# A gated cross-attention block on one core: first keys transposed on TensorE, roots by logarithm and a Newton step, early scores, token mixing on GpSimd

## The edit

- Head: the first keys are not multiplied in transposed form. VectorE scales the untransposed tiles of batch 0, TensorE transposes them, ScalarE copies them out; the memory line is skipped for this batch. Constants come in four loads instead of nineteen, the first load of context is split, and 44 matmuls on the identity run at the start.
- Roots of the keys: ScalarE's logarithm and exponential, then a Newton step of five small GpSimd operations, instead of GpSimd's power. The line is written from a 32x32-block transpose by VectorE.
- Scores 0 to 3 of the next batch are issued between the `pv` products of this one; the first maximum is begun at the end of the pass.
- Token mixing: ScalarE writes four scaled copies instead of three; the sums and the final sum are on GpSimd.
- In the last batch both query halves of `pv` run interleaved, in two PSUM banks.
- The order of steps on all five engines is new, and all context and key loads are on the queue of SyncE.

```diff
-KEY_PARTS = ((0, 6), (6, KT))
+EARLY = 4
+KEY_PARTS = ((0, EARLY), (EARLY, KT))
+RAW_AHEAD = 3
+FIRST_TILES = 6
+CLOCK_UP = 44
...
 # TensorE
+            def keep_clock_up():
+                for _ in range(CLOCK_UP):
+                    nc.tensor.matmul(n_ps[:, 0:P], ident[:, :], ident[:, :], start=True, stop=True, skip_group_check=True)
+
+            def transpose_first_keys():
+                for n, (lo, hi) in enumerate(KEY_PARTS):
+                    pe.wait_ge(keys_scaled, n + 1)
+                    for i in range(lo, hi):
+                        last = transpose(s_ps[2 + i // 4][:, (i % 4) * P:(i % 4 + 1) * P], probs[1][:, i, 0:D], i % 4 == 0)
+                        if i % 4 == 3 or i == KT - 1:
+                            last.then_inc(keys_transposed, 1)
...
-                for i in range(0, 2):
-                    do(scores, b, i)
-                for n in range(11, KT):
-                    do(pv, prev, 0, n)
-                for i in range(2, 6):
+                for i in range(EARLY, 6):
                     do(scores, b, i)
                 do(transpose_y, old)
-                for i in range(6, 8):
-                    do(scores, b, i)
+                do(scores, b, 6)
                 do(queries, nxt)
-                for i in range(8, 10):
+                for i in range(7, 10):
                     do(scores, b, i)
                 do(receptance_and_key, old)
...
                 for n in range(BANKS):
                     do(shift_scores, b, n)
-                for n in range(0, 4):
-                    do(pv, b, 0, n)
                 do(transpose_queries, nxt)
-                for n in range(4, 8):
+                if nxt.known and nxt.n == 0:
+                    transpose_first_keys()
+                for n in range(0, 3):
                     do(pv, b, 0, n)
                 do(value, old)
-                for n in range(8, 11):
+                for i in range(EARLY):
+                    do(scores, nxt, i)
+                    for n in range(3 + 2 * i, 5 + 2 * i):
+                        do(pv, b, 0, n)
+                        if ends:
+                            pv(b, 1, n - 3)
+                for n in range(3 + 2 * EARLY, KT):
                     do(pv, b, 0, n)
+                    if ends:
+                        pv(b, 1, n - 3)
...
 # ScalarE
-            def logarithms(c):
-                nc.scalar.activation(log_rstd[p][:, :], rstd[p][:, 0:KT], ACT.Ln).then_inc(logs_done, 1)
+            def roots(c):
+                nc.scalar.activation(log_var[:, :], of_tiles(st, SQUARES)[:, 0:KT], ACT.Ln, bias=eps[:, :],
+                                     scale=1.0 / D).then_inc(logs_done, 1)
+                act.wait_ge(logs_done, c.upto(1, 1))
+                nc.scalar.activation(first_rstd[:, :], log_var[:, :], ACT.Exp, scale=-0.5).then_inc(roots_done, 1)
...
-                nc.scalar.activation(y_t[:, 1:1 + SQ], half_ps, ACT.Copy)
-                nc.scalar.activation(part_k[:, :], half_ps, ACT.Copy, scale=column(MUK))
-                nc.scalar.activation(part_r[:, :], half_ps, ACT.Copy, scale=column(MUR)).then_inc(y_evac, 1)
+                for rest, part, mu, other in ((rest_k, part_k, MUK, REST_K), (rest_r, part_r, MUR, REST_R)):
+                    nc.scalar.activation(rest[:, 1:1 + SQ], half_ps, ACT.Copy, scale=column(other))
+                    nc.scalar.activation(part[:, :], half_ps, ACT.Copy, scale=column(mu)).then_inc(y_evac, 1)
...
-                do(begin_tops, b)
-                do(normalise_x1, old)
-                do(logarithms, b)
                 do(copy_y, old)
                 do(queries, nxt)
                 do(gate_and_relu, old)
                 do(zero_half, b)
                 do(copy_top_rows, b)
-                for n in range(0, 6):
+                for n in range(0, 3):
                     do(exponentials, b, n)
                 do(copy_queries, nxt)
-                for n in range(6, KT):
+                for n in range(3, KT):
                     do(exponentials, b, n)
+                do(normalise_x1, prev)
+                if nxt.known and nxt.n == 0:
+                    copy_first_keys()
+                do(begin_tops, nxt)
+                do(roots, new)
...
 # GpSimd
+                nc.gpsimd.tensor_tensor(to[:, :], rest[:, 0:SQ], part[:, :], ALU.add).then_inc(mixed, 1)
...
-                do(combine, nxt)
+                do(newton, nxt)
+                do(mix, old, 0)
+                do(mix, old, 1)
+                do(value_columns, nxt)
+                do(query_bias, nxt)
                 do(residual_with_bias, prev)
-                do(query_bias, nxt)
+                do(query_roots, new)
                 do(root, prev, 0)
                 do(root, prev, 1)
+                do(final, old)
...
 # VectorE
+                nc.vector.tensor_tensor(probs[1][:, tiles, 0:D], raw[0][:, tiles, 0:D],
+                                        rstd[0][:, tiles].unsqueeze(2).broadcast_to([P, tiles.stop - tiles.start, D]),
+                                        ALU.mult).then_inc(keys_scaled, 1)
...
+                nc.vector.transpose(rstd_t[:, :], rstd[c.parity][:, :]).then_inc(rstd_turned, 1)
...
+                do(read_values, prev, 0)
                 do(maximum, b, 1)
-                do(read_values, prev, 0)
                 do(maximum, b, 2)
+                    do(turn_rstd, nxt)
                 do(maximum, b, 3)
-                do(mix, old, 0)
                 do(maximum, b, 4)
-                do(mix, old, 1)
+                do(statistics_x, new)
...
-                do(statistics, new, range(3, 6))
-                do(normalise_keys, nxt, 0)
+                do(statistics, new, range(3, 5))
                 do(read_values, prev, 1)
                 do(plus_b3, prev)
                 do(statistics_o, prev)
                 do(centre_o, prev)
-                do(statistics, new, range(6, PAIRS))
+                    do(normalise_keys, nxt, 0)
                 do(add_residual, prev)
                 do(statistics_x1, prev)
+                    do(normalise_keys, nxt, 1)
                 do(shift_x1, prev)
+                do(statistics, new, range(5, PAIRS - 1))
                 do(gated_value, old)
-                do(final, old)
```

More of the change, by code:

```diff
@@ L63, in run_pipeline @@
 def run_pipeline(engine, iteration):
-    first, last = LAG, B - AHEAD
+    first, last = LAG, 10
     assert (last - first) % 4 == 0
@@ L114, in build @@
         w_t = sb("w_t", [P, 3, D])
-        w3_bc, b3_bc = sb("w3_bc", [P, D]), sb("b3_bc", [P, D])
-        w4_raw, b4_raw = sb("w4_raw", [P, D]), sb("b4_raw", [P, D])
+        late_bc = sb("late_bc", [P, 4, D])
+        w3_bc, b3_bc, w4_raw, b4_raw = (late_bc[:, i, :] for i in range(4))
+        w3_half = sb("w3_half", [P, D])
         w4_bc, b4_bc = sb("w4_bc", [P, D]), sb("b4_bc", [P, D])
@@ L164, in build, with u_at @@
         half_ps = s_ps[BANKS - 1][:, SQ:2 * SQ]
-        u_ps = n_ps[:, 0:DV]
+        def u_at(c, t):
+            return s_ps[0][:, 0:DV] if c.known and c.n == B - 1 and t == 1 else n_ps[:, 0:DV]
         consts_in = sem("consts_in")
@@ L181, in build @@
         stats_done = sem("stats_done")
+        x_stats_done = sem("x_stats_done")
+        x_root = sem("x_root")
+        logs_done = sem("logs_done")
+        roots_done = sem("roots_done")
         combined = sem("combined")
-        logs_done = sem("logs_done")
+        keys_scaled = sem("keys_scaled")
+        keys_transposed = sem("keys_transposed")
+        rstd_turned = sem("rstd_turned")
         keys_done = sem("keys_done")
@@ L277, in store @@
                 sp.dma_start(out_tiles[c.n], result[c.parity][:, :, :]).then_inc(stored[c.parity], 16)
[L279 to L295, removed]
             def iteration(b):
                 nxt, new, old = b.shift(1), b.shift(2), b.shift(-2)
-                if b.known and b.n == -1:
-                    load_late_constants()
+                if b.known and b.n == -AHEAD:
+                    load_first_raw()
                 do(load_queries, new)
[L302 to L305, removed]
+                if nxt.known and nxt.n == 0:
+                    no_line_for_first()
+                else:
+                    do(write_line, nxt)
+                    do(read_rows, nxt)
+                if not (new.known and new.n == 0):
+                    do(load_keys, new)
+                do(load_raw, b.shift(RAW_AHEAD))
                 do(store, old)
@@ L316, in _ @@
             nc.gpsimd.memset(minus_half[:, :], -0.5).then_inc(pool_consts, 1)
-            nc.gpsimd.memset(y_t[:, 0:1], 0.0).then_inc(pool_consts, 1)
+            nc.gpsimd.memset(eps[:, :], EPS).then_inc(pool_consts, 1)
+            nc.gpsimd.memset(rest_r[:, 0:1], 0.0)
+            nc.gpsimd.memset(rest_k[:, 0:1], 0.0).then_inc(pool_consts, 1)
             nc.gpsimd.memset(top_cols[:, :, :, :].rearrange("p t g c -> p (t g c)"), 0.0).then_inc(pool_consts, 1)
             nc.gpsimd.memset(zeros[:, :], 0.0).then_inc(pool_consts, 1)
```

(111 more changed lines are left out.)

199 lines of the change are left out of this document (121 added, 78 removed).

## The computation

```python
x = x + tanh(g_xattn) * attn(layernorm(x), ctx, ctx)
#   attn: q = LN(query, w1, b1); k = LN(key, w2, b2); v = LN(value, w3, b3)
#         LN(softmax(q @ k.T / inv_scale) @ v, w4, b4)
x = x + tanh(g_ffn) * ffn(layernorm(x))
#   ffn:  x_prev = rows shifted down by one, first row zero
#         xr = mu_r * x + (1 - mu_r) * x_prev;  xk = mu_k * x + (1 - mu_k) * x_prev
#         sigmoid(xr @ Wr.T) * (square(relu(xk @ Wk.T)) @ Wv.T)
```

## The kernel as it stood

| what | value |
|---|---|
| median time | 368.85 us |
| profiled execution: its own time, its span | 370.93 us, 369.1 us |
| busy: PE / DVE / ACT / POOL | 279.5 / 262.6 / 188.3 / 129.4 us (76 / 71 / 51 / 35%) |
| granted TensorE clock, mean over the span | 0.948 |
| granted clock 345 to 357 us, 357 to 369 us | 0.64, 0.50 |
| maxima's transposes begin, two batches one after the other | 120.48 us, 139.49 us |
| VectorE's first step waits for the constants' loads | 16.9 us |
| one exponential (ACT, L643), one 128x256 sum on GpSimd (L373) | 488 ns, 728 ns |
| one mixing step on VectorE (L898, 128x256) | 526 to 533 ns |

### One profiled run, no edit

The page is one execution under the profiler, slowest core; times in us unless marked ns, Lnnn a source line. Parts: engine busy times, 40 slices in busy tenths (PEclk is TensorE's granted clock), DMA queues, the critical chain, the costliest instruction groups (busy, mean ns, idle before and its releaser), DMA issues.

```text
span 369.1 us, 6370 instructions
## 1 busy us (share of the span) xinstructions
PE 279.5 (76%) x1712; PEld 234.2 (63%) x1712; DVE 262.6 (71%) x630; ACT 188.3 (51%) x499; POOL 129.4 (35%) x203
## 2 busy tenths in 40 slices
PE   0012889888889797989897979888888889899633
PEld 0012668777777676777776868777777777777522
DVE  0164566879797979797888887788878796875241
ACT  0030161656565656556565745474656565756413
POOL 1041441352526171717070716244343526212010
PEclk9999969999999999989999998999999989999665
DMA  7937618261717171727272634536372703000000
GB/s 227 164 113 214 207 47 265 78 204 46 249 61 242 61 241 72 228 92 226 94 226 95 204 117 118 202 102 218 83 237 64 244 13 81 29 15 2 14 5 24
DMA packets 47554, 48.22 MB, mean 131 GB/s; under 512 B 5297, under 2 KB 43441, under 8 KB 47537
## 3 DMA queue, kind: packets, MB, share of 16 engines
q10 hardware_dynamic: 29184, 27.27, 23.5%
q1 hardware_dynamic: 18352, 20.76, 18.9%
HBM read 45.81 MB, written 2.20 MB: 130 GB/s over the span
## 4 chain that ended last, share of the span: by engine, by line
PE 61%; issue 13%; DVE 13%; ACT 8%; DMA 2%; POOL 2%; ACTq 1%; DVEq 0%; POOLq 0%
PE n_ps L473 23%; PE s_ps L425 22%; PE s_ps L408 6%; ACT probs L643 5%; DVE tops L801 4%; PE n_ps L516 3%; PE s_ps L448 3%; DVE mixed_r L898 2%; DVE joined L807 2%; DVE joined L813 2%; PE n_ps L485 2%; PE s_ps L527 1%; DMA rstd_rows<-rstd_line 1%; POOL rstd L353 1%; PE n_ps L513 1%
## 5 line engine op out<-in xcount | busy, mean ns | idle before, releaser
L473 PE MATMUL n_ps<-raw,probs 128*128 128x130 f32 (+1 forms) x832 | 127.6, 295 | 21.8 <-ACT probs L643 20.4
L473 PEld LDWEIGHTS n_ps<-raw,probs 128*128 128x128 f32 (+1 forms) x832 | 114.3, 203 | 35.7 <-ACT probs L643 27.9
L425 PE MATMUL s_ps<-q,keys_t 128*128 128x256 f32 x416 | 105.4, 389 | 6.5 <-DVE keys_t L788 6.2
L425 PEld LDWEIGHTS s_ps<-q,keys_t 128*128 128x128 f32 x416 | 75.5, 196 | 15.1 <-issue 6.5
L388 POOL TENSOR_SCALAR ve<-st 128x2 f32<-128x2 f32 x32 | 23.1, 721 | 174.9 <-DVE st L860 152.7
L643 ACT ACTIVATE probs<-s_ps,log_rstd 128x256 f32<-128x256 f32 x208 | 79.0, 488 | 9.4 <-PE s_ps L448 9.4
L801 DVE TENSOR_TENSOR tops<-tops,s_ps 128x512 f32<-128x512 f32 x80 | 54.7, 684 | 36.3 <-PE s_ps L425 35.9
L788 DVE TENSOR_TENSOR keys_t<-ct,rstd_rows 128x768 f32<-128x768 f32 (+1 forms) x32 | 51.8, 1620 | 8.4 <-DMA rstd_rows<-rstd_line 8.4
L777 DVE BATCH_NORM_STATS2 stats<-raw 128x6 f32<-128x256 f32 x112 | 42.0, 415 | 0.1
L353 POOL TENSOR_TENSOR rstd<-spread,minus_half 128x13 f32<-128x13 f32 x16 | 38.7, 2418 | 0.0
L485 PE MATMUL n_ps<-q_matrix,xt 128*128 128x129 f32 x64 | 10.3, 286 | 20.4 <-DVEq L751 20.4
(11 more groups left out here) (84 smaller groups left out, 340.7 us busy)
## 6 DMA issues: line engine op xcount, KB each, us to landing
raw<-in_ctx ACTq DMA_DIRECT2D x16, 832.0 KB, 5.7
ct<-in_ctx_t ACTq DMA_DIRECT2D x16, 832.0 KB, 5.2
rstd_rows<-rstd_line SPq DMA_DIRECT2D x16, 832.0 KB, 4.3
xq<-in_x SPq DMA_DIRECT2D x16, 128.0 KB, 3.8
xt<-in_x_t SPq DMA_DIRECT2D x16, 128.0 KB, 4.0
out_x<-result SPq DMA_DIRECT2D x16, 128.0 KB, 3.4
rstd_line<-rstd SPq DMA_DIRECT2D x16, 6.5 KB, 1.8
bc<-in_w SPq DMA_DIRECT2D x2, 64.0 KB, 8.3
```

The lines of the kernel that those rows point to most:

```text
L425: nc.tensor.matmul(scores_at(i), keys_t[p][:, i * P:(i + 1) * P], q[p][:, :], start=i % 2 == 0, stop=True, skip_group_check=True).then_inc ...
L473: last = nc.tensor.matmul(u_ps, probs[c.parity][0:r, i, t * P:(t + 1) * P], raw[c.place][0:r, i, :], start=n == 0, stop=n == KT - 1, skip_ ...
```

## Measured

Run time went down by 13.2%.

The changed kernel takes 321.36 us (319.47 to 322.23, 4 runs) against 368.99 us before: 47.6 us less, a ratio of 0.868 (95% interval 0.861 to 0.875). The profiled execution took 321.18 us with a span of 319.2 us. The profiled execution before, of 370.93 us, is 1.9 us above its median, so the differences between the traces add up to a little more than 47.6 us.

What follows compares the result with a forecast made beforehand. The prediction took TensorE to bound the steady passes and latency to bound head and tail. From 368.85 us it took 15 (head), 17.5 (steady passes) and 8 (tail), giving 328 us, range 318 to 341.

Steps and rivals of the forecast that it cites:

- the middle's gain: Steady passes: about 1.2 us less per batch, so 17 to 18 us over 14.5 batches, entered as 17.5 us.
- The 13 exponentials, 6.3 us, stay the floor of their stage: Steady passes: 13 exponentials at 0.49 us each, 6.3 us, were claimed to remain the least time of their stage.
- Two more scores lie under the exponentials, 0.86 us: Steady passes: two more score instructions, 0.86 us, were claimed to run during the exponentials.
- Only a small gain from the mixing: Steady passes: mixing leaves VectorE, but a GpSimd sum costs about 0.73 us behind the Newton step; only a small gain counted.
- Head: Before the first scores, which started at 34.84 us: 15 us less, part of it from early matmuls that raise the clock.
- Constants: Head: with four loads the constants were put at about 7 us, where they landed only at 16.9.
- the statistics: Head: the constants' arithmetic and seven statistics were claimed to be done by 14.5 us.
- Newton: Head: roots and the Newton step were claimed to be done by 17 us.
- The scores: Head: scaling, transposes and copies ahead of the first scores were put at 19 us; the first score had started at 34.84.
- Tail: After the steady passes: last value half (5.19 us) and its wait go under exponentials, about 1 us given back; 8 us less.

## Looking back

### Why the prediction was right, and where a step of it failed

Forecast was 328 us with a range of 318 to 341, faster; measured 321.36. The way and the range held, but the middle's gain was put at 17.5 us and came to 26.1, and half of its main cause, VectorE's late reading of a sum, was not among the terms.

- **Main cause.** In the steady passes TensorE no longer stops ahead of its value products. In the 15 passes from the first to the last turning of maxima these waits were 20.1 of 38.8 us of idle time; after the change they are gone, the idle time is 19.2 us, and an undisturbed pass takes about 17.4 us instead of 19.03. Two things took them away.
  - The first value product of each batch waited about 1.05 us until VectorE had read the other half's sum from the same PSUM region, behind statistics and a key product of 1.50 us. VectorE now reads first, and the key product has become shorter. With TensorE's and ScalarE's old order put back and VectorE's new one kept, that wait is 0.30 to 0.37 us: 4.7 us instead of 14.1 over 14 passes, so 9.4 us. This is read from traces; the order and the faster product were not tried apart.
  - The queries are turned ahead of the value products, and scores lie between these. With both put back the kernel took 329.34 us, 8.0 us more, and TensorE waited 11.2 us for exponentials.
- **What VectorE's order guards against.** With VectorE's old order alone put back the kernel took 338.56 us, 17.2 us more. That is no share of the 47.6 us: the key product ahead of the reading then waits for the memory line, 13.6 us in 13 passes, where it waited 0.2 us in the kernel before, and the clock falls in five passes.
- **"The 13 exponentials, 6.3 us, stay the floor of their stage": failed, in size and in cause.** The forecast multiplied the mean of one exponential (0.49 us) by 13, but the next begins before the one before has ended: the trace before has six in 2.29 us, and after the change all 13 with the query copy take 5.2 us (120.44 to 125.66), while TensorE works without a stop for 6.2 us (120.97 to 127.17). The next exponential starts 0.36 us after the one before, where its mean duration is 0.509 us: they overlap by about 0.15 us. (The Trainium skill, ScalarE: Activation LUTs, section "What ACT_TABLE_LOAD costs", says that ScalarE's operations back to back overlap by about 93 ns; the rows agree that they overlap, and show more.) And of the 13.7 us that the profile put down to exponentials, 9.8 stood ahead of a first value product, where the reading was the last to end.
- **"Two more scores lie under the exponentials, 0.86 us": mis-sized.** With scores 0 to 3 back in the next pass the kernel took 323.76 us, 2.4 us more, and a pass 0.29 us more, so all early scores are worth a third of what was put down for two. Queries turned sooner are worth more: with those turned late as well it took 329.34 us, 5.6 us beyond.
- **"Only a small gain from the mixing": mis-sized.** The wait for the mixing went from 5.5 us in 180 us (0.58 per pass) to 0.7 us in 170, about half a microsecond per pass, 7.5 us over the 15. In the new order the move is needed even more: with the two sums put back on VectorE the kernel took 335.00 us, 13.6 us more, as they stood behind a wait of 0.93 us for the Newton step and TensorE waited 1.1 us per pass.
- **Not forecast: the clock.** Three passes of the kernel before took 20.04, 20.82 and 19.89 us, 3.7 us in all above 19.03; in each TensorE's clock fell to its lower level for a stretch. After the change no pass but the first is disturbed so, and the granted clock over the middle is 0.99 against 0.97. The four amounts, 9.4, 8.0, 7.5 and 3.7 us, come to 28.6 us, somewhat more than the middle's 26.1, so they overlap.
- **Head: right in size, partly by luck.** 15 us were forecast, 16.3 came. Constants were put at 7 us and landed at 8.2, the statistics at 14.5 and ended at 15.2, Newton at 17 and ended at 17.1. The scores were put at 19 and came at 21.3, as scaling, turning and copying took 4.2 us; the faster scores made up for it (3.16 us for 14 at a clock of 0.98, 6.69 us for 16 before). That those ran at the lower clock was read from their pace; the profile's clock row shows 1.00 there. With batch 0 sent through the memory line again the kernel took 327.99 us, so the transposed first keys are worth 6.6 us, of which 1.9 us is the higher clock of the first scores. The rest of the head follows from the earlier constants; that was read from the traces and not tried alone.
- **Tail: right.** 8 us forecast, 7.5 measured between the traces: from the last turning of maxima to the last value product 9.3 us less, from there to the end 1.8 us more, where about 1 was forecast. It was not tried alone either.

The fall of the clock in the kernel before, on one of those passes, in busy time by stretch (start:end, length, then busy us and instructions of PE, PEld, DVE, ACT, POOL, the granted clock, the DMA share, GB/s):

```profile
158.00:161.00 3.00, 2.55 (x22) 2.26 (x22) 2.70 (x9) 0.96 (x3) 0.00 (x0) 1.00 0.65 255
161.00:164.00 3.00, 1.96 (x17) 1.41 (x17) 2.84 (x8) 2.37 (x7) 0.00 (x0) 0.96 0.00 0
164.00:167.00 3.00, 2.86 (x14) 2.56 (x13) 2.93 (x9) 1.66 (x5) 0.96 (x3) 0.50 0.00 0
```

and the same in the kernel with VectorE's old order put back:

```profile
143.40:146.40 3.00, 1.71 (x15) 1.07 (x12) 2.15 (x6) 2.67 (x8) 0.00 (x0) 0.97 0.74 266
146.40:149.40 3.00, 3.00 (x13) 2.81 (x12) 2.15 (x7) 2.56 (x8) 0.99 (x3) 0.50 0.69 200
```

In both, TensorE was busy 1.96 and 1.71 of 3.00 us, and in the next stretch had half its clock (1.2 GHz) although it was busy again. So a short wait can cost twice: over the middle the kernel with VectorE's old order has a granted clock of 0.95. Other passes of the kernel before had as little work (1.82 of 3 us from 143 to 146) and kept their clock, so the rows don't say which wait brings the clock down.

### What to carry to other kernels

Multiply a count by the pace at which an operation follows itself, not by its mean duration, before calling it a floor. Where the named releaser of a wait was done long before, read in the code what else the instruction waits for, and look up which of those ended last; the culprit is often a long step that stands ahead of a short one on another engine. On an engine with a fixed list, put the step that frees a buffer ahead of those that only prepare the next batch, above all of one that waits for a transfer.

### What the hardware showed that was not expected

The key product got faster by its layout alone. Over 45 to 290 us, by shape, before and after:

```profile
L788 DVE TENSOR_TENSOR keys_t<-ct,rstd_rows 128x896 f32<-128x896 f32 x13 | 22.6, 1739 | 0.0
L788 DVE TENSOR_TENSOR keys_t<-ct,rstd_rows 128x768 f32<-128x768 f32 x13 | 19.5, 1501 | 0.2 <-DMA rstd_rows<-rstd_line 0.2
```

```profile
L939 DVE TENSOR_TENSOR keys_t<-ct,rstd_rows 128x1152 f32<-128x1152 f32 x14 | 18.8, 1341 | 0.0
L939 DVE TENSOR_TENSOR keys_t<-ct,rstd_rows 128x512 f32<-128x512 f32 x14 | 9.7, 692 | 0.0
```

Per element that is (1739 - 1501) / 128 = 1.86 ns before and (1341 - 692) / 640 = 1.01 ns after. Before, the elements were read in runs of 6 or 7 and each was written 128 elements from the one before; after, all three streams come in runs of 32. A pass needs 2.03 instead of 3.24 us for it, 1.2 us of VectorE that the forecast did not count. The Trainium skill (Vector Engine (DVE) Microarchitecture Reference, section "5.2 Measured stream behaviour on trn2") states about 1.05 ns per column for runs of two or more adjacent words and 1.71 ns for a destination that hops 4 KiB with every element; the rows are near both, 1.01 and 1.86 ns, with hops of 512 bytes. What of the gain this is by itself was not tried; with the old order of TensorE, ScalarE and VectorE put back, a pass in which the memory line was in time had a wait of 0.61 us ahead of its first value product, where the kernel before had 1.05, which points to about 0.4 us per pass.
